# Weighted values of attention as two 512-column matmuls, and the LayerNorm applies of the groups on ScalarE

## The diff under test

Of three weighted-value products, low v x high p and high v x high p now come from one matmul with 128 weight columns [v_hi, v_lo] and all 512 columns of the transposed probabilities, and high v x low p from a second with the weights [0, v_hi]. So rows 0 to 63 of the bank hold the main product and rows 64 to 127 the two corrections. ScalarE copies rows 64 to 127 to SBUF (`attended_small`), VectorE adds them to rows 0 to 63 in two instructions, one for each half of the heads, into `o_sum` (`attended_sum`), ScalarE takes the high part of `o_sum`, and GpSimd the low part, which VectorE took before. `attend` now stands between the scores and the hidden layer instead of in the hidden layer's middle. In the groups (not ahead of them) the LayerNorm applies go from VectorE (subtract mean, multiply) to ScalarE (scale and shift; VectorE computes the shift in one more small instruction). They stand at steps 4, 5 and 7 of a group.

```diff
+        vv = sb("vv", [P, 2, 3 * DH], F32R)
+        zero_hi, hi_lo = [[vv[:, b, DH * i:DH * i + P] for b in range(2)] for i in range(2)]
+        v_hi, v_lo = [vv[:, :, DH * (i + 1):DH * (i + 2)] for i in range(2)]
+        o_small, o_sum = odd_t[0:DH, :], sb("o_sum", [P, 2, P])
...
+            def attended_lo(u):
+
+                pool.wait_ge(oh_done, u + 1)
+                pool.tensor_tensor(oT[1][:, :, :], o_sum[:, :, :], oT[0][:, :, :].bitcast(F32), ALU.subtract
+                                   ).then_inc(o_ready, 1)
...
+                    if s >= 2:
+                        attended_lo(u - 2)
                     pool.wait_ge(rden_done, u + 1)
...
-            def attended_hi(u, very_first):
+            def attended_small(u, very_first):
+
                 act.wait_ge(pv_filled, u + 1)
                 if not very_first:
+                    act.wait_ge(o_summed, u)
+                act.activation(o_small, pv_ps[DH:P, :], ACT.Copy).then_inc(small_copied, 1)
+
+            def attended_hi(u, very_first):
+                act.wait_ge(o_summed, u + 1)
+                if not very_first:
                     act.wait_ge(wo_done, u)
-                act.activation(oT[0][:, :, :], attended, ACT.Copy).then_inc(oh_done, 1)
+                act.activation(oT[0][:, :, :], o_sum[:, :, :], ACT.Copy).then_inc(oh_done, 1)
...
+            def normalized(tiles, dst, col, done):
+
+                for i, t in enumerate(tiles):
+                    at = slice(col + i, col + i + 1)
+                    ins = act.activation(dst[:, i, :], t, ACT.Identity, bias=shift[:, at], scale=ry[:, at])
+                ins.then_inc(done, 1)
...
+                    if s == 4 and not first:
+                        normalized(x_tiles(g - 1), xn[:, 0:2, :], 4, x1norm_done)
+                    if s == 5 and not last:
+                        normalized([ct[:, i, :] for i in range(2)], xn[:, 2:4, :], 0, cnorm_done)
+                    if s == 7 and not last:
+                        normalized(x_tiles(g + 1), xn[:, 0:2, :], 2, xnorm_done)
                     if first and s == 0:
                         hidden_tanh(s, g, first, last)
+                    if s >= 2:
+                        attended_small(u - 2, first and s == 2)
                     if s == NU + 1 and last:
                         expert_hi(2)
-                    if s >= 2:
-                        attended_hi(u - 2, first and s == 2)
+                    if s >= NU:
+                        attended_hi(u - 2, False)
...
                         for h in range(4):
+                            if h == 3 and s >= 2:
+                                attended_hi(u - 2, first and s == 2)
                             done = act.activation(pr[:, s % 2, h, :], sc_ps[s % 2][:, h * P:(h + 1) * P], ACT.Exp,
...
-            def attended_lo(u):
-                dve.wait_ge(oh_done, u + 1)
-                dve.tensor_tensor(oT[1][:, :, :], attended, oT[0][:, :, :].bitcast(F32), ALU.subtract
-                                  ).then_inc(o_ready, 1)
+            def attended_sum(u, very_first):
+
+                dve.wait_ge(small_copied, u + 1)
+                if not very_first:
+                    dve.wait_ge(o_ready, u)
+                for a in range(2):
+                    done = dve.tensor_tensor(o_sum[DH * a:DH * a + DH, :, :], o_main[:, :, a, :], o_added[:, :, a, :], ALU.add)
+                done.then_inc(o_summed, 1)
...
-                v = [[t[:, s % 2, DH * (1 - a):DH * (1 - a) + P] for a in range(2)] for t in vv]
                 if not very_first:
-                    pe.wait_ge(o_ready, u)
+                    pe.wait_ge(o_summed, u)
                 pe.wait_ge(pTh_done, u + 1)
-                for n, (w, a) in enumerate(((1, 0), (1, 1), (0, 0), (0, 1))):
-                    pe.matmul(attended, v[w][a], heads[0][:, :, a, :], start=n == 0, stop=False, skip_group_check=True)
+                pe.matmul(pv_ps[:, :], hi_lo[s % 2], pT[0], start=True, stop=False, skip_group_check=True)
                 pe.wait_ge(pT_ready, u + 1)
-                for a in range(2):
-                    done = pe.matmul(attended, v[0][a], heads[1][:, :, a, :], start=False, stop=a == 1,
-                                     skip_group_check=True)
-                done.then_inc(pv_filled, 1)
+                pe.matmul(pv_ps[:, :], zero_hi[s % 2], pT[1], start=False, stop=True, skip_group_check=True
+                          ).then_inc(pv_filled, 1)
...
                     for i in range(2):
-                        if i == 1 and s >= 2:
-                            attend(u - 2, s, first and s == 2)
...
+                    if 2 <= s < NU:
+                        attend(u - 2, s, first and s == 2)
                     if s < NU:
                         hidden(s)
```

More of the change, by code:

```diff
@@ L36 @@
 NEWTON = 3
-LN_STEPS = 8 + 3 * NEWTON
+LN_STEPS = 9 + 3 * NEWTON
 RSQRT_GUESS = 0x5F3759DF
@@ L130, in program @@
         wkv = [sb("wkv_h", [P, KT, P], F32R), sb("wkv_l", [P, KT, P], F32R)]
-        odd_h = [sb("odd_h_h", [P, KT, P], F32R), sb("odd_h_l", [P, KT, P], F32R)]
+        odd_t = sb("odd_t", [P, 2 * KT * P], F32R)
+        odd_h = [odd_t[:, KT * P * i:KT * P * (i + 1)].rearrange("p (k n) -> p k n", k=KT) for i in range(2)]
         wf1_t = weights[:, 4096:12288].rearrange("p (a k n) -> p a k n", a=2, k=KT)
@@ L163, in program @@
         kz = [sb("kz_h", [P, 2, 2, P], F32R), sb("kz_l", [P, 2, 2, P], F32R)]
-        vv = [sb("vv_h", [P, 2, 3 * DH], F32R), sb("vv_l", [P, 2, 3 * DH], F32R)]
+        vv = sb("vv", [P, 2, 3 * DH], F32R)
+        zero_hi, hi_lo = [[vv[:, b, DH * i:DH * i + P] for b in range(2)] for i in range(2)]
+        v_hi, v_lo = [vv[:, :, DH * (i + 1):DH * (i + 2)] for i in range(2)]
+        o_small, o_sum = odd_t[0:DH, :], sb("o_sum", [P, 2, P])
         pr = norm_probs[:, 1, :].rearrange("p (s h n) -> p s h n", s=2, h=4)
@@ L179, in program @@
         var = sb("var", [P, 6])
+        shift = sb("shift", [P, 6])
         rt = sb("rt", [P, 6])
@@ L275, in program @@
         sc_ps, t_ps, pv_ps, out_ps, mix_ps = bank[0:2], bank[2], bank[3], bank[4], bank[5:8]
-        attended = pv_ps[:, 0:GT].rearrange("p (m n) -> p m n", m=2)
+        o_main = pv_ps[0:DH, :].rearrange("p (m a n) -> p m a n", m=2, a=2)
+        o_added = o_small.bitcast(F32).rearrange("p (m a n) -> p m a n", m=2, a=2)
         up_ps, dn_ps = bank[0:4], [*bank[5:8], bank[4]]
@@ L325, in program @@
         pv_filled = sem("pv_filled")
+        small_copied = sem("small_copied")
+        o_summed = sem("o_summed")
         oh_done = sem("oh_done")
@@ L694, in iteration @@
                         split_lo(CHUNK_SLOT[s])
+                attended_lo(g * NU + NU - 2)
                 if not last:
                     transposed_lo(xnT, g * 2 + 4, xnT_ready)
+                attended_lo(g * NU + NU - 1)
                 if first:
@@ L788, in values_hi @@
                     act.wait_ge(pv_filled, g * NU + NU)
-                act.activation(vv[0][:, :, DH:2 * DH], turned_values(b), ACT.Copy).then_inc(vh_done, 1)
+                act.activation(v_hi, turned_values(b), ACT.Copy).then_inc(vh_done, 1)
             def queries_hi(pair, g, first, last):
@@ L806, in probs_hi, with x_tiles @@
                 act.activation(pT[0][:, :], t_ps[:, :], ACT.Copy).then_inc(pTh_done, 1)
+            def normalized(tiles, dst, col, done):
[3 more added lines that the diff above has]
+                ins.then_inc(done, 1)
+            def x_tiles(g):
+                return [xs[:, bass.ds(g * 2 + i, 1), :].rearrange("p a n -> p (a n)") for i in range(2)]
             def hidden_high(s, g, first, last):
@@ L829, in iteration @@
                         hidden_high(s - 1, g, first, last)
+                    if s == 4:
+                        act.wait_ge(ln_step, ln_base(g + 1) + LN_STEPS)
+                        act.activation(gates_in[:, 1:2], gates[:, 1:2], ACT.Copy)
+                    if s == 4 and not first:
[4 more added lines that the diff above has]
+                        normalized(x_tiles(g + 1), xn[:, 0:2, :], 2, xnorm_done)
                     if first and s == 0:
                         hidden_tanh(s, g, first, last)
+                    if s >= 2:
+                        attended_small(u - 2, first and s == 2)
                     if s == NU + 1 and last:
                         expert_hi(2)
-                    if s >= 2:
-                        attended_hi(u - 2, first and s == 2)
+                    if s >= NU:
+                        attended_hi(u - 2, False)
                     if s < NU:
@@ L1026, in norm_step @@
                                              ALU.mult, ALU.add)
+                elif k == LN_STEPS - 1:
+                    done = dve.scalar_tensor_tensor(shift[:, c], mean[:, c], -1.0, ry[:, c], ALU.mult, ALU.mult)
                 elif k % 3 == 2:
@@ L1084, in values_lo @@
                 dve.wait_ge(vh_done, gn + 1)
```

(26 more changed lines are left out.)

## The computation

```
xn = layer_norm(x, ln_g, ln_b);  cn = layer_norm(context, cln_g, cln_b)
q = (xn @ Wq) in 16 heads * scale;  k, v = split(cn @ Wkv)          # one k, one v for all heads
attn = softmax(q k^T);  out = (attn v) in 1024 columns @ Wo
ff = xn @ Wff1;  h, gate = split(ff);  out = out + (silu(gate) * h) @ Wff2
x = x + tanh(g_xattn) * out
x = x + tanh(g_ffn) * (sum over the top 2 of 8 experts + shared expert)(layer_norm(x))
```

## Where the time went without the edit

| what | value |
|---|---|
| time, median of 3 (lowest to highest) | 528.87 us (528.22 to 529.89) |
| span of the profiled execution | 526.1 us |
| TensorE matmul busy, whole span | 496.2 us (94%), 4026 matmuls |
| VectorE, ScalarE, GpSimd busy, whole span | 407.3 us (77%), 327.4 us (62%), 283.9 us (54%) |
| one low-part subtraction of GpSimd, 128x256 out of SBUF | 743 ns, mean of 64 |
| granted TensorE clock in 38 of the first 39 fortieths of the span | 0.9 or more of full speed |
| share of TensorE in the chain that ended last | 60%, VectorE 15%, DMA 9%, ScalarE 4% |

### Profiler output for the unedited kernel

How to read it: one execution, slowest core, us unless ns; L and a number is a source line. 1 busy time by engine, 2 the same in 40 slices (tenths; PEclk the granted TensorE clock), 3 DMA queues, 4 the chain that set the end, 5 groups by cost and what they waited for, 6 DMA issues and landing times.

```text
span 526.1 us, 13958 instructions
## 1 busy us (share of the span) xinstructions
PE 496.2 (94%) x4026; PEld 480.9 (91%) x4026; DVE 407.3 (77%) x1263; ACT 327.4 (62%) x1093; POOL 283.9 (54%) x325
## 2 busy tenths in 40 slices
PE   8789899999999999999999999999999999999980
PEld 7789899999999999999999999999998788999980
DVE  6887778688787878786887888787767898888860
ACT  3667556766675675667656756766585635777760
POOL 2638726454543654364545536553676343688883
PEclk9999999999999999999999999999999999999995
DMA  5660300111003010300110030004198986889863
GB/s 172 199 221 26 99 2 33 32 67 66 32 20 120 21 34 8 120 32 31 73 58 32 20 120 21 21 1 171 42 343 262 411 326 175 139 133 153 140 82 40
DMA packets 40214, 53.86 MB, mean 102 GB/s; under 512 B 4598, under 2 KB 34219, under 8 KB 39147
## 3 DMA queue, kind: packets, MB, share of 16 engines
q1 hardware_dynamic: 31856, 41.48, 23.8%
q0 software_dynamic: 8000, 11.86, 12.7%
q10 hardware_dynamic: 314, 0.01, 0.0%
HBM read 28.15 MB, written 25.21 MB: 101 GB/s over the span
## 4 chain that ended last, share of the span: by engine, by line
PE 60%; DVE 15%; DMA 9%; issue 6%; ACT 4%; POOL 2%; POOLq 1%; SPq 0%; DVEq 0%; ACTq 0%
PE bank L1599 11%; PE bank L1601 11%; PE bank L1600 11%; DMA out_x<-norm_probs,th 7%; PE bank L1683 4%; PE bank L1695 4%; PE bank L1788 4%; PE bank L1778 4%; PE bank L1699 3%; PE bank L1686 3%; PE bank L1793 2%; PE bank L1614 2%; DVE norm_probs L1039 2%; DMA spare<-in_L_xattn_Wq 2%; ACT norm_probs L843 2%
## 5 line engine op out<-in xcount | busy, mean ns | idle before, releaser
L636 POOL TENSOR_TENSOR norm_probs<-norm_probs,rden 128x512 f32<-128x512 f32 x64 | 67.4, 1053 | 103.6 <-DVE rden L1249 103.1
L1599 PE MATMUL bank<-acts,weights 128*128 128x256 f32 x384 | 109.4, 285 | 2.0 <-POOL weights L606 1.6
L1600 PE MATMUL bank<-acts,weights 128*128 128x256 f32 x384 | 108.0, 281 | 0.0
L1601 PE MATMUL bank<-acts,weights 128*128 128x256 f32 x384 | 107.7, 281 | 0.0
L843 ACT ACTIVATE norm_probs<-bank,nmax 128x128 f32<-128x128 f32 x256 | 90.4, 368 | 22.2 <-DVE nmax L1199 22.1
L641 POOL TENSOR_TENSOR acts<-uf,acts 128x256 fp32r<-128x256 f32 x64 | 47.5, 743 | 71.7 <-ACT acts L814 71.6
L1599 PEld LDWEIGHTS bank<-acts,weights 128*128 128x128 f32 x384 | 72.6, 189 | 2.9 <-issue 2.3
L1601 PEld LDWEIGHTS bank<-acts,weights 128*128 128x128 f32 x384 | 72.5, 189 | 0.0
L1600 PEld LDWEIGHTS bank<-acts,weights 128*128 128x128 f32 x384 | 72.3, 188 | 0.0
L752 POOL DMA_INDIRECT out_x<-norm_probs,th x39 | 60.8, 1558 | 20.6 <-DMA out_x<-norm_probs,th 11.1
L814 ACT ACTIVATE acts<-uf 128x256 fp32r<-128x256 f32 x64 | 26.8, 419 | 62.4 <-DVE uf L1189 62.2
(11 more groups left out here) (256 smaller groups left out, 1540.5 us busy)
## 6 DMA issues: line engine op xcount, KB each, us to landing
parked<-stage SPq DMA_DIRECT2D x12, 512.0 KB, 3.5
weights<-parked SPq DMA_DIRECT2D x6, 1024.0 KB, 10.7
slot_rows<-tf SPq DMA_DIRECT2D x8, 680.0 KB, 6.5
spare<-slot_rows SPq DMA_DIRECT2D x39, 136.0 KB
ct<-in_ctx SPq DMA_DIRECT2D x8, 256.0 KB, 2.7
xs<-in_x SPq DMA_DIRECT2D x8, 256.0 KB, 7.1
stage<-in_L_ffn_up_w SPq DMA_DIRECT2D x8, 256.0 KB, 2.8
stage<-in_L_ffn_down_w SPq DMA_DIRECT2D x8, 256.0 KB, 3.1
```

The costliest lines, as they stand in the source:

```text
L636: pool.tensor_tensor(pr[:, s % 2], pr[:, s % 2], rden[:, s % 2, :].unsqueeze(2).broadcast_to((P, 4, P)), ALU.mult).then_inc(probs_ready, 1)
L1599: pe.matmul(ps, wts[1], mov[0], start=first, stop=False, skip_group_check=True)
L1600: pe.matmul(ps, wts[0], mov[0], start=False, stop=False, skip_group_check=True)
L1601: return pe.matmul(ps, wts[0], mov[1], start=False, stop=last, skip_group_check=True)
```

## Expected

TensorE was taken to bound the groups: 0.26 us less for each of 64 units, 16.6 us in all, less 8 us of waits, leaves 8 to 9 us of gain. Forecast 520 us, range 511.5 to 529.

## Measured

Run time went up by 9.5%.

The changed kernel took 580.11 us (median of 5, 576.27 to 580.76) against 528.74 us (median of 5, 528.20 to 529.89) of the kernel before on the same chip: 1.0954 times as long, with a 95% interval of 1.0922 to 1.0985. That is 51 us more; the profiled executions have spans of 574.4 and 526.1 us.

What follows compares the result with a forecast made beforehand.

Steps and rivals of the forecast that it cites:

- The saving of TensorE, 0.26 us a unit: Weighted values' matmuls on TensorE: 0.46 us instead of 0.72 a unit, 16.6 us less in all over 64 units.
- The cost on the others, read as shares: Added work in the groups: ScalarE some 7 us more in each 44; VectorE no net change; each about 85% of shorter time.
- the forecast 85%: Busy share expected of ScalarE and VectorE in the shorter groups, from 65% and 80% before.
- no net change: VectorE per group loses six applies, up to 0.84 us each; per unit loses a 0.42 subtraction, gains two additions of about 0.4.
- The loop, about 4.5 us a unit: Attend, copy, four exponentials and values' high part, probabilities' two parts, handovers: about 4.5 us against TensorE's 4.4 without queries.
- the waits of 0.1 to 0.15 us a unit: TensorE's expected average waits from earlier attend and the closing loop, 8 us in all.
- The waits of attend, the weighted values' matmuls, 0.2 and 0.5 us in the step shown: Attend, 0.7 us sooner in its step, would wait 0.2 us, then 0.5, for the probabilities' high and low parts.
- The strongest way to the other side: Copy ahead of exponentials and applies hold up ScalarE; TensorE waits over 0.35 us a unit for probabilities; near 535 us.

## Looking back

### Why the prediction was wrong

The main cause of the outcome: the change took 0.25 us a unit off TensorE, and put onto ScalarE and VectorE, in program orders that they pass through once a step, a ScalarE copy of 0.60 us, two VectorE additions of together 0.84 us for one subtraction of 0.42, a handover to GpSimd and, at three of eight steps, 1.1 us of applies on ScalarE. TensorE was not the only engine that bounded the groups: in some steps of the kernel before, the work that ScalarE and VectorE hand to each other was as long as TensorE's own. So with the two matmuls alone (the corrections left out of the result) the kernel took 524.8 us, a gain of 4.8, and the added work lost 55 us. With the copy alone taken out of the changed kernel, 580.1 us fell to 549.2, so 31 us are the copy's in this place. The 24 us between 549.2 and 524.8 belong to the additions, GpSimd's low part, the new places of the weighted values' matmuls and of the values' high part, and the applies, together. The applies alone cost the kernel before 2.8 us; taken back from the changed kernel they gave 4.6 us by the medians and 2.1 by the profiled executions, with intervals that overlap.

Point by point. A step is counted from one start of the hidden layer's high part on ScalarE to the next; a group of two sequences has eight.

- **The saving of TensorE, 0.26 us a unit.** As a rate it was right: 0.47 us for the new pair against 0.72. To count it as 16.6 us of time was wrong. It rested on TensorE's idle time of 0.4 in 44 us, read as "the others have slack". With the two matmuls alone, a group fell by 0.80 us of the 2.0, and three of its steps (5.60, 5.05 and 5.05 us) stayed as they were. In one of them the round of ScalarE and VectorE, from one hidden value to the next, took 5.05 us without a gap already in the kernel before, and in another VectorE was busy for 4.97 of 5.04 us. An engine that is 99% busy and one whose round is equally long look the same in a busy share.
- **The cost on the others, read as shares.** ScalarE came to 72% and VectorE to 75% of the changed stretch, below the forecast 85%, because the stretch held less work. As a mean these shares hid single steps: in step 3 to 4 VectorE was busy for 5.55 of 5.66 us. VectorE's work was put at no net change, and its busy time rose from 407.3 to 419.1 us. Shares also say nothing of the place: one and the same extra ScalarE copy in the kernel before cost 9.0 us ahead of the exponentials and 3.6 us behind the tanh. An apply on ScalarE took 0.59 us, or 1.08 for two back to back, not 0.4 each.
- **The loop, about 4.5 us a unit, and the waits of 0.1 to 0.15 us a unit that were read from it.** The step that failed. A loop of the weighted values' matmuls, copy, exponentials and the two parts of the probabilities was summed to about 4.5 us, hardly over TensorE's 4.4, and all waits were put at 8 us. Measured, a unit of the middle groups became 0.67 us longer although 0.25 were saved, so the waits were some 0.9 us. Three things were missing. The loop that decided in step 5 to 6 closes over ScalarE's and VectorE's own program order and also holds the hidden's high part (0.42), the two hidden products (0.41 and 0.42), a copy of logits (0.40) and the applies (1.08): 6.22 us in the trace, where the step took 5.05 before. Where the values' high part stands behind VectorE's sum, the sum is in the loop too: without the copy, step 2 to 3 still took 5.17 us against 4.60 before, with ScalarE waiting 0.51 us for it. And the group's end, where no exponentials cover the sum, grew by 2.0 us. A second loop over TensorE's order, through the values' high part, GpSimd's low part, the projection and the next scores, is what the reorderings point to and was not shown by itself: the copy put ahead of the hidden's high part took 587.5 us, the projection a step later 572.9 us (one execution), both together 561.7, where the sum of the two effects would be 580.3.
- **The waits of attend, the weighted values' matmuls, 0.2 and 0.5 us in the step shown.** Waits there were but small: 5.2 us for the probabilities' low part in 310 us of trace. The large ones, 30.5 us, were at the projection, which the prediction did not look at. They were a sign and not the cause: moved a step later, the projection waited 5.6 us, attend 18.5 us instead, and the steps kept their length.
- **The strongest way to the other side** was the right one in kind (copy ahead of the exponentials and applies hold up ScalarE), and undersized: it was given 535 us and 0.35 us a unit, where a unit of the middle groups lost 0.67 us (5.3 us in a group of eight) beside the 0.25 that were to be won. A slower kernel was given a chance of 0.13.

The Trainium skill's page "Trainium Architecture — The Big Picture", section "Inside one NeuronCore", says that each engine runs its own instruction stream and that they meet only through semaphores. The trace agrees, and shows the other side of it: ScalarE sat idle for 44.7 us of 310 in front of the hidden's high part (48.9 in the kernel before) and did nothing that stood behind it in its order. In the kernel before, the extra copy behind the tanh used that idle time, which fell to 31.1 us.

The Trainium skill's page "ScalarE: Activation LUTs", section "ACT is a hardware spline evaluator", gives 0.833 ns an element of each lane for every function. An estimate from that figure is 0.43 us for the 512 columns, on 64 partitions as on 128. The traces agree as far as they reach: 596 ns for 64x512 and 608 ns for 128x512, both above the estimate by nearly the same 0.17 to 0.18 us.

What stays open: the 24 us beside the copy were not divided by runs, though the waits for VectorE's sum (24.4 us of 310 without the copy) are a large part of what the trace shows there; neither was it measured how much of the first group's 6.7 us came from the granted clock (0.91 against 1.00 in the first 60 us), where a middle group lost 5.5 at the full clock; and since removing the copy shortens both loops and the values' way at once, its 31 us are not assigned to one loop.

### What to carry to other kernels

Before a busy engine's work is shortened, add up the round that the other engines make in one step, over their program orders as well as over the data, with every instruction that stands between two handovers. If it is as long as the busy engine's own step, the saving brings little (4.8 us of 16.6 here), and an instruction added to the round can cost most of its duration every time (31 us for 64 copies of 0.60 us in the changed kernel; 9.0 and 3.6 for the same copy in two places of the kernel before, where part of it fell into waits). Price added work by its place: ask which wait of that engine it falls into, and where an instruction behind it is waited for. Do it step by step: a mean busy share of 75% hid a step in which VectorE was full. And expect a wait that is removed at one place to appear at the next one, until the step itself is shorter.

### What was not expected of the hardware

In these traces instructions on 64 partitions cost what those on 128 cost: VectorE's 64x256 addition 416 ns against 416 ns for a 128x256 subtraction, ScalarE's 64x512 copy 596 ns against 608 ns. Splitting a result over the two halves of a bank therefore took VectorE two instructions and 0.84 us a unit, where one of 0.42 had been. The matmuls' price followed their columns: 0.12 us for 256, 0.23 to 0.24 us for 512.
